# Bucket ranks behind the second row tile, edge slots by two wide instructions

## The diff under test

The two rank matmuls are issued behind the h projection's second row tile instead of its fourth. The edge slots of a part of the columns come from two VectorE instructions over all 25 buckets, an addition with the bucket's base broadcast along the columns and a multiplication by the marks in place, instead of one fused add-and-multiply for each bucket.

```diff
             def slots_of(a, b):
 
-                for n in range(BUCKETS):
-                    last = dve.scalar_tensor_tensor(out=epos[:, n, a:b], in0=erun[:, n, a:b], scalar=efrom[0:TP, n:n + 1], in1=ehot[:, n, a:b],
-                                                    op0=ALU.add, op1=ALU.mult)
-                link(last)
+                link(dve.tensor_tensor(epos[:, :, a:b], erun[:, :, a:b],
+                                       efrom[0:TP, :].unsqueeze(2).broadcast_to([TP, BUCKETS, b - a]), ALU.add))
+                link(dve.tensor_tensor(epos[:, :, a:b], epos[:, :, a:b], ehot[:, :, a:b], ALU.mult))
                 value, base_of, quo_of = evalue[:, a:b], ebase[:, a:b], equo[:, a:b]
...
-            rows_times("h", {3: bucket_ranks})
+            rows_times("h", {1: bucket_ranks})
             rows_times("v")
```

## What the kernel has to compute

```python
xn = layernorm(x)
h = xn @ W                                  # graph convolution: the "h" projection
deg = segment_sum(ones, dst)
norm = rsqrt(deg)[src] * rsqrt(deg)[dst]
gnn = segment_sum(h[src] * norm, dst) + b
q, k, v = split(xn @ W_qkv)                 # attention with 266 random features
x = x + gnn + attention(q, k, v) @ W_proj + b_proj
x = x + experts(layernorm(x))               # one shared expert, 3 routed
```

## Where the time went without the edit

| | |
|---|---|
| time, median of 3 executions | 1187.92 us (1186.75 to 1190.2) |
| profiled execution: span, from first to last instruction | 1186.1 us |
| mean granted TensorE clock in it | 0.987 |
| TensorE matmul busy | 1136.0 us, 96% |
| VectorE busy | 760.8 us, 64% |
| ScalarE busy | 656.9 us, 55% |
| GpSimd busy | 479.0 us, 40% |
| chain that ended last | TensorE 75%, VectorE 10%, ScalarE 6% |

### One profiled run, no edit

One profiled execution on the slowest core, in us unless ns is written; L12 is line 12 of the kernel. 1 busy time (PEld: TensorE's weight loads), 2 busy tenths in 40 slices (PEclk: granted clock), 3 DMA queues, 4 the chain that ended last, 5 costly groups with the idle time before them and its releaser, 6 DMA issues.

```text
span 1186.1 us, 21044 instructions
## 1 busy us (share of the span) xinstructions
PE 1136.0 (96%) x6492; PEld 1005.0 (85%) x6493; DVE 760.8 (64%) x1223; ACT 656.9 (55%) x1040; POOL 479.0 (40%) x392
## 2 busy tenths in 40 slices
PE   6989999999989999999999999999999999999994
PEld 6989998888665778889999998888888989999884
DVE  7881454365587456525966875747775896665983
ACT  3222575165400154346786684857767878386963
POOL 1188888888802000443322522313443552123631
PEclk8989999999999999999999999999999999999998
DMA  9030003340300330156697575565776969377943
GB/s 317 16 92 3 2 2 69 109 158 3 91 8 8 112 120 14 28 141 228 213 335 237 202 280 155 205 210 191 303 267 224 362 201 336 91 279 278 360 129 90
DMA packets 62961, 191.85 MB, mean 162 GB/s; under 512 B 13868, under 2 KB 15207, under 8 KB 62917
## 3 DMA queue, kind: packets, MB, share of 16 engines
q1 hardware_dynamic: 51188, 173.01, 39.6%
q0 software_dynamic: 11728, 18.27, 9.2%
HBM read 178.81 MB, written 15.16 MB: 164 GB/s over the span
## 4 chain that ended last, share of the span: by engine, by line
PE 75%; DVE 10%; ACT 6%; issue 4%; DMA 2%; ACTq 1%; DVEq 1%; SPq 0%; POOL 0%; POOLq 0%
PE banks L1977 24%; PE banks L1957 23%; PE banks L1709 3%; PE banks L1857 3%; PE banks L1692 3%; PE banks L1879 3%; PE banks L1927 2%; PE banks L1781 2%; PE banks L1759 2%; ACT kfeat L1452 2%; PE banks L1724 2%; PE banks L1920 2%; ACT kfeat L1447 1%; PE banks L1934 1%; DVE epos L943 1%
## 5 line engine op out<-in xcount | busy, mean ns | idle before, releaser
L737 POOL DMA_INDIRECT edge_dram<-epair,eslot x165 | 218.1, 1322 | 99.1 <-issue 99.1
L814 POOL DMA_INDIRECT out<-ysb,sidx x27 | 110.2, 4081 | 220.4 <-issue 213.4
L522 ACT ACTIVATE w2hi<-w2raw 128x1536 fp32r<-128x1536 f32 x96 | 139.1, 1483 | 90.1 <-DMA w2raw<-in_L_ffn_fc_w 80.9
L535 DVE TENSOR_TENSOR w2lo<-w2raw,w2hi 128x1536 fp32r<-128x1536 f32 x96 | 164.3, 1752 | 23.1 <-ACT w2hi L522 23.1
L1977 PE MATMUL banks<-w2hi,hthi 128*128 128x384 f32 x624 | 160.9, 338 | 0.4 <-DVE htlo L1231 0.4
L1977 PE MATMUL banks<-w2lo,hthi 128*128 128x384 f32 x624 | 158.7, 335 | 0.0
L1977 PE MATMUL banks<-w2hi,htlo 128*128 128x384 f32 x624 | 158.5, 334 | 0.0
L522 ACT ACTIVATE w1hi<-w1raw 128x1536 fp32r<-128x1536 f32 x96 | 137.4, 1498 | 24.4 <-DMA w1raw<-in_L_ffn_fc_w 22.5
L1957 PE MATMUL banks<-w1hi,xthi 128*128 128x512 f32 x486 | 139.9, 396 | 3.1 <-POOL w1lo L535 3.1
L535 DVE TENSOR_TENSOR w1lo<-w1raw,w1hi 128x1536 fp32r<-128x1536 f32 x80 | 141.5, 1830 | 0.2 <-issue 0.2
L1957 PE MATMUL banks<-w1lo,xthi 128*128 128x512 f32 x486 | 137.5, 391 | 0.0
(11 more groups left out here) (344 smaller groups left out, 1853.4 us busy)
## 6 DMA issues: line engine op xcount, KB each, us to landing
w1raw<-in_L_ffn_fc_w SPq DMA_DIRECT2D x96, 768.0 KB
w2raw<-in_L_ffn_fc_w SPq DMA_DIRECT2D x96, 768.0 KB, 6.6
xs<-in_x SPq DMA_DIRECT2D x10, 336.0 KB
edge_dram<-epair,eslot POOLq DMA_INDIRECT x165
wg<-in_L_gnn_W SPq DMA_DIRECT2D x1, 2304.0 KB, 12.3
wv<-in_L_mix_W_qkv SPq DMA_DIRECT2D x1, 2304.0 KB, 13.6
wk<-in_L_mix_W_qkv SPq DMA_DIRECT2D x1, 2304.0 KB, 17.5
wq<-in_L_mix_W_qkv SPq DMA_DIRECT2D x1, 2304.0 KB
```

What stands on the lines that cost most here:

```text
L522: act.activation(unit(w2hi if second else w1hi, second, u), unit(w2raw if second else w1raw, second, u), ACT.Copy).then_inc(w2_hi if secon ...
L535: eng.tensor_tensor(unit(w2lo if second else w1lo, second, u), unit(w2raw if second else w1raw, second, u), unit(w2hi if second else w1hi, ...
L737: pool.indirect_dma_start(out=edge_dram, out_offset=bass.IndirectOffsetOnAxis(ap=eslot[:, k:k + 1], axis=0), in_=epair[:, k, :].bitcast(I3 ...
L814: pool.indirect_dma_start(out=out, out_offset=bass.IndirectOffsetOnAxis(ap=sidx[:, 0:1], axis=0), in_=ysb[:, :], in_offset=None, bounds_ch ...
```

## A guess before measuring

The prediction took TensorE, busy 96% of the span, as the bound: 1187.9 us less the stall's 6.55 gives 1181.4, and half a microsecond for small later waits makes 1182 us, between 1178.5 and 1187.

## On the chip

Run time stayed within half a per cent, down by 0.31%.

| | before | after |
|---|---|---|
| median | 1188.13 us (1186.75 to 1194.25, 20 executions) | 1185.22 us (1183.34 to 1188.23, 20 executions) |
| span of the profiled execution | 1186.1 us | 1184.5 us |
| mean granted TensorE clock in it | 0.987 | 0.986 |
| TensorE busy | 1136.0 us | 1135.8 us |
| VectorE busy | 760.8 us | 753.8 us |

The ratio is 0.9969 with a 95% interval from 0.9961 to 0.9978: faster by 3.7 us (2.6 to 4.6). The ratio goes by all executions; the two medians are 2.9 us apart. The profiled execution took 1186.22 us, 1.0 above the median. Beside other kernels in later rounds the changed kernel stood at 0.9976 (0.9965 to 0.9988).

What follows compares the result with a forecast made beforehand.

Steps and rivals of the forecast that it cites:

- The stall and its price: TensorE's stall at the last v weights: 6.55 us lost, about 3.9 idle, the rest half clock behind it.
- VectorE's time: VectorE up to the v weights: some 9.7 us earlier, from 4.74 us of vanished rank waiting and wide slot passes.
- The ranks alone are enough for the stall: At the v weights: even if the wide passes save nothing, the ranks' 4.74 us cover TensorE's 3.9 us idle time.
- The rival: At edge counting: early TensorE meets operands no earlier, idles, falls to half clock; near 1190 us, unlikely (slower: 0.05).
- TensorE recovers the whole 6.55 us: At the v weights, ready near 73 before TensorE asks at 78.6: 6.55 us gained, not 9.7, giving 1181.4 us.
- half a microsecond left for later: In later stages, also bound by TensorE: small waits grow by half a microsecond, making the forecast 1182 us.

## Looking back

### Why the prediction was right at the stall and too high at the end

The main cause of the measured gain, 3.7 us (ratio 0.9969), is that the rank matmuls come earlier. That removes TensorE's stall at the second half of v, and it also starts the edge scatter earlier, so that what TensorE wins there is not lost at the edge counting. With the rank move alone the kernel took 1185.37 us (ratio 0.9972), which is the whole gain that can be measured; with the wide slot instructions alone, which remove the stall too, 1189.83 us (1.0011), no gain.

- **The stall and its price.** The prediction took 6.55 us from the tile behind the stall, 3.9 us of idleness and the rest the half clock behind it. Right: that tile came 7.0 us earlier (81.29 instead of 88.32 us), 6.5 of them won at the stall, with the clock at 1.00 where it had been 0.50.
- **VectorE's time.** It said 9.7 us earlier, 4.74 of them from the ranks, at an estimated 3.8 us for two wide passes over 1,700 elements. Measured: 9.3 us earlier, 4.8 from the ranks, 1.92 and 1.93 us for the passes. The Trainium skill, "VectorE: DVE Perf Modes", in its section on the TRN2 errata, says that instructions with SBUF sources pay a fixed extra latency each, so that many small tiles pay it often; this case agrees, with 5.12 us for 25 instructions and 1.92 for one pass over the same elements.
- **The ranks alone are enough for the stall.** The prediction said that their 4.74 us cover the 3.9 of idleness. Right: with the rank matmuls moved alone the stall is gone. Of the wide instructions it said only that they bring VectorE forward as well, and in the end they added nothing that can be measured. With them alone the stall is gone too, but the edge list was a second bound. TensorE came to the edge counting 5.8 us ahead of the kernel before and ahead of the list, waited 3.16 us, ran on at half the clock and was 2.2 us ahead behind it. With the last 8 of 165 columns left out of the scatter besides, VectorE read the list 3.1 us earlier, without a wait, and TensorE was 5.3 us ahead on both sides of the counting. That kernel took 1187.29 us; its ratio of 0.9992 (0.9978 to 1.0005) lies below the 1.0011 (0.9997 to 1.0024) with all columns, but the intervals overlap.
- **The rival.** That TensorE meets operands that are not earlier at the counting, idles and falls to the half clock was named as the way to the other side, near 1190 us, and held unlikely because the scatter starts earlier as well. Right for the whole change: the last scatter moved from 320.0 to 314.0 us and VectorE did not wait. With the wide instructions alone it moved by 0.8 us, and this rival came true, at 1189.83 us.
- **The step that failed: "TensorE recovers the whole 6.55 us", with half a microsecond left for later.** The kernel took 1185.22 us and not 1182. Of the 6.5 us won at the stall 3.7 remained (2.6 to 4.6), so some 2.8 were lost later and not 0.5. About 2.0 of them went to TensorE's half clock behind two pauses that both kernels have, one ahead of the first transposes of the query features and one in the experts. In one trace of the changed kernel the clock fell to half behind pauses of 1.73 and 1.72 us, and TensorE's lead over the kernel before fell from 7.0 to 5.9 and from 5.9 to 2.8 us. In another trace of the same kernel, with pauses of 1.72 and 1.53 us, the clock stayed full and the execution took 1181.6 us, the predicted size. With transposes that nothing reads put into these two pauses the changed kernel went from 0.9976 to 0.9956 of the time before in the same rounds, 2.0 us in the means. The kernel before gained nothing from them (1.0005), and with the pauses filled in both kernels the change is worth 5.7 us (1189.74 to 1184.05), near the 6.0 that the prediction counted on. The mean clock agrees: the half clock in and behind the stall lasted 6.8 us in the trace of the kernel before, worth 3.4/1186 = 0.003 of the mean, but the mean over many executions was 0.987 with and without the change. So about as much half clock as vanished at the stall stood elsewhere.

The Trainium skill, "TensorE: Matmul & The Clock Gate", in its part on the clock gate, says that the sampling of activity runs freely and does not restart with the kernel. The two traces of one kernel, with 0.50 and 1.00 behind nearly the same pause, fit that.

Left open: why the kernel before, which has the same two pauses, loses less at them. Its one trace shows the full clock behind both. But all three traces with the transposes, that of the kernel before among them, show a new wait of 1.45 to 2.13 us for first-layer weights in the experts, so a gain at its pauses may have been lost again there. Nor is it shown why most executions with the wide instructions alone were slower than the profiled one (1186.62 us against a median of 1189.83), beyond their lower mean clock of 0.984.

### What to carry to other kernels

A stall that feeds the busiest engine is priced by the time from one finished tile to the next, half clock included; but the gain at the end can be smaller where that engine pauses later, as here, where the same pause brought the half clock back in one execution and not in another. Before summing two savings, find every chain that meets the busy engine again later: here a 267 us scatter arrived just in time, and only the half that also started it earlier was worth anything. For a few tenths of a per cent, one profile of each kernel misleads; compare the granted clock over many executions and look behind the same pause in two traces.

### What was not expected of the hardware

- The same kernel showed granted clocks of 0.50 and 1.00 over the same 6.8 us in two executions, behind pauses of 1.72 and 1.53 us, with 23 and 41 matmuls. Its executions spread from 1181.6 to 1188.2 us.
- One VectorE addition of 125x768 took 4.11 us instead of 0.95 while GpSimd subtracted 128x1536 beside it, in the changed kernel with the last 8 columns of edges left out of the scatter. The Trainium skill, "GPSIMD Engine Reference", lists the SBUF interfaces as shared with VectorE, with contention for instructions of two SBUF inputs; the rows agree, GpSimd's own instruction taking 4.06 us there and 3.44 in the changed kernel.
